# Attention and feed-forward block: order of steps 0, 1, 3 and 4 on three engines, three staging places, turned exponentials stored without gaps

## The chip, the cores and the metric

One core of one Trainium2 chip runs the whole program. The metric is the device time of one execution in microseconds (us). Three executions of the kernel before took 1145.62, 1148.97 and 1149.92 us; their median is 1148.97 us. Besides its compute engines (TensorE, in the profile PE and PEld; VectorE, DVE; ScalarE, ACT; GpSimd, POOL) the core has a queue processor SP that issues DMA transfers. ACT issues some too.

## The reference

Input is x [4, 1024, 128] in fp32. One layer of causal attention with 16 heads of 64, then layer norm, then a small gated feed-forward (RWKV channel mix), then layer norm again:

```python
q, k, v = heads(x @ Wq), heads(x @ Wk), heads(x @ Wv)
s = einsum('bhid,bhjd->bhij', q * 64 ** -0.5, k)
p = where(causal_mask, 0.0, exp(s - max(s)))
out = (p @ v) / (sum(p) + 1e-8)
x = layernorm(x + out @ Wo + bo)
xr, xk = mu_r * x + (1 - mu_r) * x_prev, mu_k * x + (1 - mu_k) * x_prev
x = layernorm(x + sigmoid(xr @ W_r) * (relu(xk @ W_k) ** 2 @ W_v))
```

## The kernel before, in words

**Pairs and steps.** Work goes by pairs of heads: 4 batches times 8 pairs are 32 pairs p. A pair has 8 steps t, one for each tile of 128 query rows. In step t TensorE computes the scores of tile t for head a = 0 and a = 1 (L758), against all 1024 keys, 12 matmuls in all. q and k are kept as a high and a low part (fp32r), hence three products each. DVE takes a head's scores out of PSUM with the scale and the row's minimum of the negated values (`evacuate`, L585). POOL masks the diagonal block (`mask`, L340). ACT takes the exponential with its row sum (`exp_of`, L434). `tile` is a ring of four slots, so that the evacuation of step t waits until the exponentials of step t - 2 have been turned.

**Turning.** The values product needs the exponentials transposed. Tiles 0 to 3 are turned by TensorE one step later (`turn_tile` of PE, L771) into a PSUM bank, and ACT copies them from there to `pt` (`take_turned`, L472 and L479). Tiles 0 and 1 have one such turn for both heads; tiles 2 and 3 have two, one a head. Tiles 4 to 7 are turned in 32 x 32 blocks by DVE one step later (`turn_tile` of DVE, L596) into `stage`, and SP moves the blocks to `pt` with 16 transfers a unit (`move`, L290), where a unit is two tiles. Tile 7 is turned in step 0 of the next pair.

**The values.** `values(p, k)` (L808) multiplies `pt` by v: k = 0 (units 0 and 1) in step 7 of its own pair, k = 1 (unit 2) in step 5 and k = 2 (unit 3) in step 6 of the next pair. I call them pv0, pv1 and pv2. ACT copies the result out (`take_values`, L457), POOL multiplies it by the reciprocal row sums (`norm`, L347), TensorE multiplies by Wo (`project_out`, L819), ACT copies (`take_out`, L462) and POOL adds to y (`add_out`, L354). The reciprocals go from DVE (`recips_of`, step 0) through DRAM (`column_recips`, ACT's queue, L485, step 0) and are spread over 64 partitions each by two more transfers (`spread_recips`, L492, step 1) into `rb`.

**Projections.** In steps 0 to 3 TensorE computes the four parts of q and k of the next pair (`qk_of`, L694), ACT copies each to one of two halves of `x1t` (`take_qk`, L441), and POOL splits it into the high and low part one step later (`split`, L332 and L334). v comes in steps 0 and 1 (`v_of`, L703; `take_v`, L447). In six pairs there are also four transposes of x for the next batch in step 1.

**Order and waits.** Each engine has one hand-written program order: the loops over p and t at L356 (POOL), L495 (ACT), L636 (DVE) and L836 (PE). An engine never goes past an instruction that waits. Three double PSUM banks `ps_s` serve the scores. All else of TensorE shares two banks `ps_x`, given out in turn by the list of `users_of_banks`: a user waits (`drained`) until the user two places before it has been copied out. In step 4 of POOL come mask(4, 0), mask(4, 1), split 3; in step 3 come mask(3, 0), mask(3, 1), norm(p - 1, 0), split 2.

Of the kernel before, what the change touches and what calls it, by code (L numbers as in the profile page):

```python
# [10 lines left out]
P = 128  # L11
# [18 lines left out]
UNIT_COLS = [(2 * u + 2) * 32 for u in range(UNITS)]  # L30
UNIT_AT = [16 * sum(UNIT_COLS[:u]) for u in range(UNITS)]
# [41 lines left out]
def users_of_banks(p, t):  # L73
    users = []
    turned = [("quad", p, TURN_AT[t], n) for n in range(len(TURNED_IN[TURN_AT[t]]))
              ] if t in TURN_AT and p < ALL_PAIRS else []
    if t == 0 and 1 < p:
        users.append(("out", p - 2, 1))
    if t in V_AT and p < ALL_PAIRS:
        users.append(("v", p // 2, 2 * (p % 2) + V_AT[t]))  # L80
    users += turned[0:1]
    if t in QK_AT and p + 1 < ALL_PAIRS:
        users.append(("qk", p + 1, QK_AT[t]))
    if t == OUT0_AT and 0 < p <= ALL_PAIRS:
# [28 lines left out]
def build(nc, x, wq, wkv, wo, bo, w_r, w_k, w_v, mu_r, mu_k, out):  # L113
    r_dram = nc.dram_tensor("recips", [2, 2, N], F32).ap()

    with ExitStack() as ctx:
# [21 lines left out]
        stage = [sb(f"stage{n}", [P, 16 * UNIT_COLS[2 + n]]) for n in range(2)]  # L138
        pt = sb("pt", [P, 16 * sum(UNIT_COLS)])
# [4 lines left out]
        full = [x1t[:, 1:1 + HALF], x1t[:, 1 + HALF:1 + N]]  # L144
# [17 lines left out]
        def stage_unit(u):  # L162
            return stage[u - 2][:, :].rearrange("p (x b c) -> p x b c", x=4, b=4)

        def pt_unit(u):
            return pt[:, UNIT_AT[u]:UNIT_AT[u] + 16 * UNIT_COLS[u]].rearrange("p (x a c) -> p x a c", x=4, a=4)

        idle = pt[:, UNIT_AT[3]:UNIT_AT[3] + 4 * N]  # L170
# [36 lines left out]
        s_gaps = sem("s_gaps")  # L207
# [50 lines left out]
        def _(sp):  # L258
# [19 lines left out]
            def move(p, u):  # L278

                if p == 0 and u == 2:  # L280
                    sp.wait_ge(s_gaps, 2)
                    sp.wait_ge(f_wt, 1)
                if p == 0 and u == 3:
                    sp.wait_ge(s_wlo, 3)
                    sp.wait_ge(s_w0lo, 3)
                at_least(sp, s_pv, 3 * (p - 1) + u)
                sp.wait_ge(s_turned, 8 * p + 4 * (u - 2) + 4)
                for a in range(4):
                    for b in range(4):
                        sp.dma_start(pt_unit(u)[32 * b:32 * b + 32, :, a, :], stage_unit(u)[32 * a:32 * a + 32, :, b, :]  # L290
                                     ).then_inc(s_moved[u - 2], 16)
# [11 lines left out]
        def _(pool):  # L303
# [9 lines left out]
            for n in range(2):  # L313
                pool.memset(stage[n][:, :], 0.0).then_inc(s_gaps, 1)


# [7 lines left out]
            def split(p, n):  # L324
                what, c = QK[n]
                dst = qs if what == "q" else ks
                hi, lo = (dst[:, p % 2, h, c * HALF:(c + 1) * HALF] for h in (0, 1))
                done = 4 * (p - 1) + n

                at_least(pool, s_scores, SLOTS * (p - 1))  # L330
                pool.wait_ge(s_full, done + 1)
                pool.tensor_copy(hi, full[n % 2]).then_inc(s_qkhi, 1)  # L332
                pool.wait_ge(s_qkhi, done + 1)
                pool.tensor_tensor(lo, full[n % 2], hi.bitcast(F32), ALU.subtract).then_inc(s_qklo, 1)  # L334
# [38 lines left out]
        def _(act):  # L373
# [63 lines left out]
            def take_qk(p, n):  # L437
                done = 4 * (p - 1) + n
                act.wait_ge(s_proj, done + 1)
                at_least(act, s_qklo, done - 1)  # L440
                act.activation(full[n % 2], ps_x[BANK["qk", p, n]][:, :], ACT.Copy).then_inc(s_full, 1)  # L441
# [23 lines left out]
            def take_turned(p, t, n):  # L465
# [5 lines left out]
                if t == 0:  # L471
                    act.activation(pt_unit(0)[:, 0::2, :, 0:32],  # L472
                                   bank[:, 0:2 * P].rearrange("p (x a i) -> p x a i", x=2, a=4), ACT.Copy
                                   ).then_inc(s_pt, 1)
                    return
                for m, a in enumerate(heads):
                    cols = bank[:, m * (t + 1) * P:(m + 1) * (t + 1) * P].rearrange("p (j a i) -> p j a i", a=4, i=32)
                    place = pt_unit(t // 2)[:, 2 * a + t % 2, :, 0:32 * (t + 1)].rearrange("p a (j i) -> p j a i", i=32)
                    act.activation(place, cols, ACT.Copy).then_inc(s_pt, 1)  # L479
# [15 lines left out]
            for p in range(ALL_PAIRS + 1):  # L495
                for t in range(TILES):
# [52 lines left out]
        def _(dve):  # L549
# [38 lines left out]
            def turn_tile(p, t, a):  # L588
# [4 lines left out]
                if p == 0 and t == 4 and a == 0:  # L593
                    dve.wait_ge(s_gaps, 2)
                dve.wait_ge(s_exp, SLOTS * p + 2 * t + a + 1)
                dve.transpose(stage_unit(u)[:, 2 * a + t % 2, :, 0:32 * (t + 1)],  # L596
# [88 lines left out]
        def _(pe):  # L685
# [106 lines left out]
            def values(p, k, units):  # L792
# [7 lines left out]
                for u in units:  # L800
                    cols = (u % 2) * 2 * P
                    final = 2 * u + 1
                    for j in range(final + 1):

                        second = j == final
                        for a in range(2):
                            moving = pt_unit(u)[:, 2 * a + second:2 * a + 2, :, 32 * j:32 * j + 32]
                            ins = mm(bank[a * DH:(a + 1) * DH, cols + second * P:cols + 2 * P],  # L808
# [108 lines left out]
```

## Time and profile before

| what | value |
|---|---|
| median of three runs | 1148.97 us (1145.62 to 1149.92) |
| profiled execution, its own time | 1145.66 us |
| its span (first to last instruction) | 1143.9 us |
| granted TensorE clock, mean | 0.982 (1.00 from 100 to 1000 us) |
| busy: PE, PEld | 1042.7 us (91%), 675.9 us (59%) |
| busy: DVE, ACT, POOL | 924.4 us (81%), 735.7 us (64%), 565.8 us (49%) |
| packets of SP's queue | 157984, 123.60 MB |
| packets of ACT's queue | 14400, 17.44 MB |

The profile is of one execution. Busy shares are averages; an engine at 91% may still wait at a few places in each pair, and the timeline of one pair shows where. A start time is counted from the start of the span.

### The profile page before, as it was taken

How to read it: one execution, taken by the hardware profiler on the slowest of the kernel's cores; microseconds unless marked ns; L12 is line 12 of the kernel's file. 1: busy time of each engine (PE TensorE's matmuls, PEld its weight loads, DVE VectorE, ACT ScalarE, POOL GpSimd, SP SyncE). 2: the span in 40 equal slices, each digit the busy share in tenths (PEclk: the TensorE clock that was granted, in tenths of full speed). 3: DMA queues.
4: the chain of work that ended last, by engine and by line, in shares of the span. 5: the costliest groups of instructions: out<-in, count | busy, mean ns of one | idle time of the engine just before them, and what ended most of it. 6: DMA issues, size and time to landing. Idle time of an engine off the chain costs nothing.

```text
span 1143.9 us, 21976 instructions
## 1 busy us (share of the span) xinstructions
PE 1042.7 (91%) x7411; PEld 675.9 (59%) x7411; DVE 924.4 (81%) x1588; ACT 735.7 (64%) x1666; POOL 565.8 (49%) x904
## 2 busy tenths in 40 slices
PE   7899999999999999999999999999999999987653
PEld 5566666666666665666666666666666666654432
DVE  5888888888888887888888888888887878887497
ACT  5766666666666676666676766666666666665354
POOL 7355555554555555545555555454555555443100
PEclk9999999999999999999999999999999999999887
DMA  5365566665556666655655666555556666556411
GB/s 154 82 131 125 129 129 146 149 135 126 120 111 128 133 139 148 143 119 117 129 125 125 134 148 148 126 127 114 125 125 131 144 148 141 120 114 136 83 38 37
DMA packets 172497, 142.44 MB, mean 125 GB/s; under 512 B 26849, under 2 KB 167905, under 8 KB 172385
## 3 DMA queue, kind: packets, MB, share of 16 engines
q1 hardware_dynamic: 157984, 123.60, 49.7%
q10 hardware_dynamic: 14400, 17.44, 6.8%
q8 instruction: 59, 0.97, 0.4%
q14 instruction: 54, 0.43, 0.1%
HBM read 21.17 MB, written 2.36 MB: 21 GB/s over the span
## 4 chain that ended last, share of the span: by engine, by line
PE 45%; DVE 23%; issue 12%; POOL 10%; DMA 5%; ACT 2%; SPq 2%; ACTq 1%; DVEq 0%; POOLq 0%
PE ps_s L758 18%; PE ps_x L808 17%; DVE tile L585 12%; DVE stage L596 6%; POOL ot L347 4%; DMA rb<-recips 4%; PE ps_x L819 4%; POOL tile L340 2%; POOL qs L334 2%; PE ps_x L694 2%; PE ps_x L771 2%; SPq L290 2%; PE ps_x L703 1%; POOL qs L332 1%; DVE stats L611 1%
## 5 line engine op out<-in xcount | busy, mean ns | idle before, releaser
L585 DVE TENSOR_SCALAR_CACHE_REDUCE tile<-ps_s 128x1024 f32<-128x1024 f32 x512 | 604.5, 1217 | 175.3 <-PE ps_s L758 173.9
L434 ACT ACTIVATE tile<-tile,neg_max 128x640 f32<-128x640 f32 (+7 forms) x512 | 394.3, 773 | 178.9 <-POOL tile L340 175.2
L758 PE MATMUL ps_s<-ks,qs 64*128 64x512 f32 x3072 | 426.0, 409 | 9.1 <-DVE tile L585 7.0
L340 POOL TENSOR_SCALAR_AFFINE_SELECT tile<-tile 128x128 f32<-128x128 f32 x512 | 148.2, 292 | 426.2 <-DVE tile L585 424.6
L758 PEld LDWEIGHTS ps_s<-ks,qs 64*128 64x128 f32 x3072 | 270.2, 185 | 116.1 <-DVE tile L585 39.3
L808 PE MATMUL ps_x<-pt,vs 128*64 128x256 f32 (+1 forms) x2560 | 270.4, 362 | 2.8 <-DMA pt<-stage 2.8
L596 DVE STREAM_TRANSPOSE stage<-tile 128x640 f32<-128x640 f32 (+3 forms) x256 | 249.7, 1014 | 0.0
L808 PEld LDWEIGHTS ps_x<-pt,vs 128*64 128x64 f32 x2560 | 173.6, 137 | 111.2 <-issue 37.7
L694 PE MATMUL ps_x<-xs,ws 128*128 128x512 f32 x381 | 121.7, 428 | 15.2 <-ACT vs L447 14.5
L347 POOL TENSOR_TENSOR ot<-ot,rb 128x512 f32<-128x512 f32 x64 | 99.2, 1550 | 66.3 <-ACT ot L457 56.1
L771 PE MATMUL ps_x<-ident,tile 128*128 128x128 f32 x640 | 113.8, 284 | 11.9 <-ACT tile L434 10.4
L771 PEld LDWEIGHTS ps_x<-ident,tile 128*128 128x128 f32 x640 | 69.8, 140 | 83.8 <-issue 58.0
L479 ACT ACTIVATE pt<-ps_x 128x256 f32<-128x256 f32 (+2 forms) x192 | 90.6, 489 | 31.7 <-PE ps_x L771 29.0
L441 ACT ACTIVATE x1t<-ps_x 128x512 f32<-128x512 f32 x124 | 74.5, 600 | 55.8 <-PE ps_x L694 34.5
L434 ACT ACTIVATION_READ_ACCUMULATOR tile<-tile,neg_max 128x1 f32 x512 | 97.2, 190 | 0.0
L819 PE MATMUL ps_x<-ot,wos 128*128 128x512 f32 x128 | 73.0, 652 | 25.6 <-POOL ot L347 25.6
L354 POOL TENSOR_TENSOR y<-y,ot 128x512 f32<-128x512 f32 x64 | 82.9, 1295 | 7.1 <-ACT ot L462 7.1
L694 PEld LDWEIGHTS ps_x<-xs,ws 128*128 128x128 f32 x381 | 62.8, 191 | 34.1 <-ACT vs L447 21.9
L334 POOL TENSOR_TENSOR qs<-x1t,qs 128x512 fp32r<-128x512 f32 x62 | 79.5, 1282 | 5.3
L334 POOL TENSOR_TENSOR ks<-x1t,ks 128x512 fp32r<-128x512 f32 x62 | 78.9, 1273 | 5.1
L462 ACT ACTIVATE ot<-ps_x 128x512 f32<-128x512 f32 x64 | 38.2, 597 | 48.3 <-PE ps_x L819 48.3
L703 PEld LDWEIGHTS ps_x<-ws,xs 128*128 128x128 f32 x384 | 49.8, 188 | 28.7 <-ACT ot L457 16.2
(73 smaller groups left out, 528.9 us busy)
## 6 DMA issues: line engine op xcount, KB each, us to landing
pt<-stage SPq DMA_DIRECT2D x512, 128.0 KB, 4.6
pt<-stage SPq DMA_DIRECT2D x512, 96.0 KB, 2.2
rb<-recips ACTq DMA_DIRECT2D x64, 256.0 KB, 5.0
out<-y SPq DMA_DIRECT2D x4, 512.0 KB, 3.2
y<-in_L_attn_x SPq DMA_DIRECT2D x3, 512.0 KB, 8.7
pt<-in_L_attn_Wkv SPq DMA_DIRECT2D x2, 384.0 KB, 6.9
pt<-in_L_attn_x SPq DMA_DIRECT2D x2, 256.0 KB, 4.3
wos<-in_L_attn_Wo SPq DMA_DIRECT2D x1, 512.0 KB, 7.1
```

Of the source, the lines that this page charges most:

```text
L334: pool.tensor_tensor(lo, full[n % 2], hi.bitcast(F32), ALU.subtract).then_inc(s_qklo, 1)
L340: pool.affine_select(out=block_of, in_=block_of, compare_op=ALU.is_ge, fill=fill, base=0, pattern=[[-1, P]], channel_multiplier=1).then_in ...
L347: pool.tensor_tensor(cols, cols, rb[:, :].rearrange("p (i t) -> p t i", t=TILES)[:, 4 * c:4 * c + 4, :], ALU.mult).then_inc(s_norm, 1)
L434: act.activation(cols, cols, ACT.Exp, bias=neg_max[:, at:at + 1], scale=-1.0, accum_out=sums[:, p % 2, a, t:t + 1]).then_inc(s_exp, 1)
L479: act.activation(place, cols, ACT.Copy).then_inc(s_pt, 1)
L585: dve.tensor_scalar(tile[:, at, :], ps_s[scores_at(p, t, a)][:, :], -SCALE, None, ALU.mult, ALU.min, accum_out=neg_max[:, at:at + 1]).then ...
L596: dve.transpose(stage_unit(u)[:, 2 * a + t % 2, :, 0:32 * (t + 1)], tile[:, slot_of(p, t, a), 0:(t + 1) * P].rearrange("p (j b k) -> p b j ...
L694: ins = mm(bank, ws[:, "qk".index(what), wh, r * P:(r + 1) * P], xs[:, b % XSLOTS, xh, c * HALF:(c + 1) * HALF], start=(m == 0), stop=(m = ...
L758: ins = mm(ps_s[scores_at(p, t, a)][:, c * HALF:(c + 1) * HALF], qs[rows, p % 2, qh, t * P:(t + 1) * P], ks[rows, p % 2, kh, c * HALF:(c + ...
L771: ins = turn(ps_x[BANK[unit]][:, at:at + P], tile[:, slot_of(p, t, a), j * P:(j + 1) * P], ident[:, :])
L808: ins = mm(bank[a * DH:(a + 1) * DH, cols + second * P:cols + 2 * P], vs[:, p // 2 % 2, j, p % 2, a * DH:(a + 1) * DH], moving, start=(j = ...
L819: mm(ps_x[BANK[unit]][:, :], wos[:, p % PAIRS, :], ot[:, c * HALF:(c + 1) * HALF], start=True, stop=True).then_inc(s_out, 1)
```

## The change

It has four parts.

1. **Storage.** `stage` and `pt` held four slots a unit, each as wide as the unit's wider tile. Now the narrower tile has its own width: a head's rows are (4u + 3) * 32 wide, both heads lie one behind the other, and the place of (tile, head) comes from `place_of`. A transfer of SP moves 32 runs (2816 bytes each for unit 2, 3840 for unit 3) where it moved 128 runs (768 and 1024 bytes). The gaps no longer exist, so the two memsets of `stage` by POOL and the semaphore for them go.
2. **Staging.** ACT's copy of part n of q and k goes to one of three places (n = 0 and 3 share one), and its wait on POOL's splits is relaxed to match.
3. **Order on PE and ACT.** Step 1: the turn of tile 0 comes before v. Step 4: the second turn of tile 3 comes before `project_out`. On ACT the second `take_turned` of steps 3 and 4 now stands between the two exponentials of the step, `take_out(p - 1, 0)` goes from step 4 to step 5, and `spread_recips` goes before the exponentials of step 1. The list of bank users changes with PE's order.
4. **Order on DVE.** The turn of tile 7, head 1, goes from the end of step 0 to between the two evacuations of step 1.

```diff
-UNIT_COLS = [(2 * u + 2) * 32 for u in range(UNITS)]
-UNIT_AT = [16 * sum(UNIT_COLS[:u]) for u in range(UNITS)]
+HEAD_COLS = [(4 * u + 3) * 32 for u in range(UNITS)]
+UNIT_COLS = [2 * cols for cols in HEAD_COLS]
+UNIT_AT = [4 * sum(UNIT_COLS[:u]) for u in range(UNITS)]
...
+    users += turned[0:1]
     if t in V_AT and p < ALL_PAIRS:
         users.append(("v", p // 2, 2 * (p % 2) + V_AT[t]))
-    users += turned[0:1]
     if t in QK_AT and p + 1 < ALL_PAIRS:
         users.append(("qk", p + 1, QK_AT[t]))
+    users += turned[1:]
     if t == OUT0_AT and 0 < p <= ALL_PAIRS:
         users.append(("out", p - 1, 0))
-    users += turned[1:]
...
-        full = [x1t[:, 1:1 + HALF], x1t[:, 1 + HALF:1 + N]]
+        full2 = sb("full2", [P, HALF])
+        full = [x1t[:, 1:1 + HALF], x1t[:, 1 + HALF:1 + N], full2[:, :], x1t[:, 1:1 + HALF]]
...
+        def place_of(t, a):
+            at = a * HEAD_COLS[t // 2] + t % 2 * 32 * t
+            return slice(at, at + 32 * (t + 1))
...
             def move(p, u):
-                    sp.wait_ge(s_gaps, 2)
...
-                        sp.dma_start(pt_unit(u)[32 * b:32 * b + 32, :, a, :], stage_unit(u)[32 * a:32 * a + 32, :, b, :]
+                        sp.dma_start(pt_unit(u)[32 * b:32 * b + 32, a, :], stage_unit(u)[32 * a:32 * a + 32, b, :]
                                      ).then_inc(s_moved[u - 2], 16)
...
-            for n in range(2):
-                pool.memset(stage[n][:, :], 0.0).then_inc(s_gaps, 1)
...
             def take_qk(p, n):
-                at_least(act, s_qklo, done - 1)
+                at_least(act, s_qklo, done - {0: 0, 1: 3, 2: 3, 3: 2}[n])
... ACT, for t in range(TILES):
+                    if t in TURN_AT and p < ALL_PAIRS:
+                        take_turned(p, TURN_AT[t], 0)
                     if t in V_AT and p < ALL_PAIRS:
                         take_v(p // 2, 2 * (p % 2) + V_AT[t])
-                    if t in TURN_AT and p < ALL_PAIRS:
-                        take_turned(p, TURN_AT[t], 0)
                     if t in QK_AT and p + 1 < ALL_PAIRS:
                         take_qk(p + 1, QK_AT[t])
-                    if t == OUT0_AT and 0 < p:
+                    if t == OUT0_AT + 1 and 0 < p:
                         take_out(p - 1, 0)
-                    if t in TURN_AT and p < ALL_PAIRS and len(TURNED_IN[TURN_AT[t]]) > 1:
-                        take_turned(p, TURN_AT[t], 1)
...
+                    if t == 1 and p > 0:
+                        spread_recips(p - 1)
                     if p < ALL_PAIRS:
                         exp_of(p, t, 0)
+                    if t in TURN_AT and p < ALL_PAIRS and len(TURNED_IN[TURN_AT[t]]) > 1:
+                        take_turned(p, TURN_AT[t], 1)
+                    if p < ALL_PAIRS:
                         exp_of(p, t, 1)
                     if t == 0 and p > 0:
                         column_recips(p - 1)
-                    if t == 1 and p > 0:
-                        spread_recips(p - 1)
... DVE, for t in range(TILES):
                     if p < ALL_PAIRS:
                         evacuate(p, t, 0)
+                    if t == 1 and p > 0:
+                        turn_tile(p - 1, TILES - 1, 1)
+                    if p < ALL_PAIRS:
                         evacuate(p, t, 1)
...
                         turn_tile(q, u, 0)
-                        turn_tile(q, u, 1)
+                        if u < TILES - 1:
+                            turn_tile(q, u, 1)
... PE, for t in range(TILES):
+                    if t in TURN_AT and p < ALL_PAIRS:
+                        turn_tile(p, TURN_AT[t], 0)
                     if t in V_AT and p < ALL_PAIRS:
                         v_of(p // 2, 2 * (p % 2) + V_AT[t])
-                    if t in TURN_AT and p < ALL_PAIRS:
-                        turn_tile(p, TURN_AT[t], 0)
                     if t in QK_AT and p + 1 < ALL_PAIRS:
                         qk_of(p + 1, QK_AT[t])
+                    if t in TURN_AT and p < ALL_PAIRS and len(TURNED_IN[TURN_AT[t]]) > 1:
+                        turn_tile(p, TURN_AT[t], 1)
                     if t == OUT0_AT and 0 < p:
                         project_out(p - 1, 0)
-                    if t in TURN_AT and p < ALL_PAIRS and len(TURNED_IN[TURN_AT[t]]) > 1:
-                        turn_tile(p, TURN_AT[t], 1)
```

## Rows read from the trace of the kernel before

**Rows 1.** Waits from 47 to 1010 us: engine line <- releaser: us in total, times, longest.

```profile
PE ps_x L694 <- ACT vs L447: 14.0, 30, 0.5
PE ps_x L819 <- POOL ot L347: 12.3, 30, 1.3
PE ps_x L771 <- ACT tile L434: 9.8, 34, 0.4
```

**Rows 2.** Timeline of one pair, TensorE: start us, us, line, operation [idle before].

```profile
635.67 0.96 PE L694 MATMUL ps_x<-xs,ws 128*128 128x512 f32 x3 [0.47 <-ACT vs L447]
...
638.15 0.92 PE L771 MATMUL ps_x<-ident,tile 128*128 128x128 f32 x4
...
639.70 1.65 PE L758 MATMUL ps_s<-ks,qs 64*128 64x512 f32 x12
...
644.92 0.63 PE L771 MATMUL ps_x<-ident,tile 128*128 128x128 f32 x4 [0.32 <-ACT tile L434]
645.80 1.13 PE L819 MATMUL ps_x<-ot,wos 128*128 128x512 f32 x2 [0.25 <-POOL ot L347]
...
648.89 2.60 PE L808 MATMUL ps_x<-pt,vs 128*64 128x256 f32 x24
```

**Rows 3.** The same stretch, weight loads of TensorE (PEld).

```profile
638.62 0.20 PEld L771 LDWEIGHTS ps_x<-ident,tile 128*128 128x128 f32 x2 [0.28 <-ACT tile L434]
```

**Rows 4.** The same pair, VectorE.

```profile
630.30 1.18 DVE L585 TENSOR_SCALAR_CACHE_REDUCE tile<-ps_s 128x1024 f32<-128x1024 f32 x1
...
631.42 1.22 DVE L585 TENSOR_SCALAR_CACHE_REDUCE tile<-ps_s 128x1024 f32<-128x1024 f32 x1
...
632.56 0.17 DVE L602 TENSOR_SCALAR sums_eps<-sums 128x16 f32<-128x16 f32 x1
632.83 0.25 DVE L606 RECIPROCAL recips_sb<-sums_eps 128x16 f32<-128x16 f32 x1
633.00 2.31 DVE L596 STREAM_TRANSPOSE stage<-tile 128x1024 f32<-128x1024 f32 x2
...
636.35 1.22 DVE L585 TENSOR_SCALAR_CACHE_REDUCE tile<-ps_s 128x1024 f32<-128x1024 f32 x1
...
662.52 1.19 DVE L585 TENSOR_SCALAR_CACHE_REDUCE tile<-ps_s 128x1024 f32<-128x1024 f32 x1
```

**Rows 5.** The same pair, GpSimd.

```profile
637.65 0.29 POOL L340 TENSOR_SCALAR_AFFINE_SELECT tile<-tile 128x128 f32<-128x128 f32 x1 [0.85 <-DVE tile L585]
...
643.92 0.29 POOL L340 TENSOR_SCALAR_AFFINE_SELECT tile<-tile 128x128 f32<-128x128 f32 x1 [0.67 <-DVE tile L585]
644.18 1.56 POOL L347 TENSOR_TENSOR ot<-ot,rb 128x512 f32<-128x512 f32 x1
...
647.60 0.54 POOL L340 TENSOR_SCALAR_AFFINE_SELECT tile<-tile 128x128 f32<-128x128 f32 x2
```

**Rows 6.** The same pair, ScalarE and its queue (ACTq).

```profile
637.97 0.51 ACT L434 ACTIVATE tile<-tile,neg_max 128x256 f32<-128x256 f32 x1 [0.22 <-POOL tile L340]
638.03 0.46 ACTq L492 DMA_DIRECT2D rb<-recips  x1
...
638.53 0.62 ACTq L492 DMA_DIRECT2D rb<-recips  x1
...
647.46 0.60 ACT L479 ACTIVATE pt<-ps_x 128x512 f32<-128x512 f32 x1
647.96 0.82 ACT L434 ACTIVATE tile<-tile,neg_max 128x640 f32<-128x640 f32 x1
```

**Rows 7.** VectorE after the last pair, operations that wait for the one before them.

```profile
1085.32 1.27 DVE L674 TENSOR_TENSOR tile<-tile,ps_x 128x512 f32<-128x512 f32 x2
1086.63 1.23 DVE L677 TENSOR_TENSOR tile<-tile 128x1024 f32<-128x1024 f32 x1
```

**Rows 8.** All spreading transfers L492, from issue to landing.

```profile
DMA to landing us min/median/max: 3.6/5.0/6.5
```

**Rows 9.** TensorE after the last pair.

```profile
1070.68 3.46 PE L808 MATMUL ps_x<-pt,vs 128*64 128x256 f32 x32 [2.79 <-DMA pt<-stage]
```

More of the change, by code:

```diff
@@ L29 @@
 UNITS = TILES // 2
-UNIT_COLS = [(2 * u + 2) * 32 for u in range(UNITS)]
-UNIT_AT = [16 * sum(UNIT_COLS[:u]) for u in range(UNITS)]
+HEAD_COLS = [(4 * u + 3) * 32 for u in range(UNITS)]
+UNIT_COLS = [2 * cols for cols in HEAD_COLS]
+UNIT_AT = [4 * sum(UNIT_COLS[:u]) for u in range(UNITS)]
+PT_COLS = 4 * sum(UNIT_COLS)
 MOVED = 16 * 16
@@ L137, in build @@
         recips = sb("recips_sb", [P, 2, 2, TILES])
-        stage = [sb(f"stage{n}", [P, 16 * UNIT_COLS[2 + n]]) for n in range(2)]
-        pt = sb("pt", [P, 16 * sum(UNIT_COLS)])
+        stage = [sb(f"stage{n}", [P, 4 * UNIT_COLS[2 + n]]) for n in range(2)]
+        pt = sb("pt", [P, PT_COLS])
         ot = sb("ot", [P, N])
@@ L162, in stage_unit @@
         def stage_unit(u):
-            return stage[u - 2][:, :].rearrange("p (x b c) -> p x b c", x=4, b=4)
+            return stage[u - 2][:, :].rearrange("p (b c) -> p b c", b=4)
         def pt_unit(u):
-            return pt[:, UNIT_AT[u]:UNIT_AT[u] + 16 * UNIT_COLS[u]].rearrange("p (x a c) -> p x a c", x=4, a=4)
-        idle = pt[:, UNIT_AT[3]:UNIT_AT[3] + 4 * N]
+            return pt[:, UNIT_AT[u]:UNIT_AT[u] + 4 * UNIT_COLS[u]].rearrange("p (a c) -> p a c", a=4)
+        def place_of(t, a):
+            at = a * HEAD_COLS[t // 2] + t % 2 * 32 * t
+            return slice(at, at + 32 * (t + 1))
+        idle = pt[:, PT_COLS - 4 * N:PT_COLS]
         x_raw = [idle[:, 0:N]] + [y[:, b * N:(b + 1) * N] for b in range(1, B)]
@@ L206, in build @@
         s_pt = sem("s_pt")
-        s_gaps = sem("s_gaps")
         s_moved = [sem(f"s_moved{u}") for u in range(2)]
@@ L331, in split @@
                 pool.wait_ge(s_full, done + 1)
-                pool.tensor_copy(hi, full[n % 2]).then_inc(s_qkhi, 1)
+                pool.tensor_copy(hi, full[n]).then_inc(s_qkhi, 1)
                 pool.wait_ge(s_qkhi, done + 1)
-                pool.tensor_tensor(lo, full[n % 2], hi.bitcast(F32), ALU.subtract).then_inc(s_qklo, 1)
+                pool.tensor_tensor(lo, full[n], hi.bitcast(F32), ALU.subtract).then_inc(s_qklo, 1)
             def mask(p, t, a):
@@ L439, in take_qk @@
                 act.wait_ge(s_proj, done + 1)
-                at_least(act, s_qklo, done - 1)
-                act.activation(full[n % 2], ps_x[BANK["qk", p, n]][:, :], ACT.Copy).then_inc(s_full, 1)
+                at_least(act, s_qklo, done - {0: 0, 1: 3, 2: 3, 3: 2}[n])
+                act.activation(full[n], ps_x[BANK["qk", p, n]][:, :], ACT.Copy).then_inc(s_full, 1)
             def take_v(i, n):
@@ L471, in take_turned @@
                 if t == 0:
-                    act.activation(pt_unit(0)[:, 0::2, :, 0:32],
+                    act.activation(pt_unit(0).rearrange("p a (x c) -> p x a c", x=2)[:, :, :, 0:32],
                                    bank[:, 0:2 * P].rearrange("p (x a i) -> p x a i", x=2, a=4), ACT.Copy
@@ L477, in take_turned @@
                     cols = bank[:, m * (t + 1) * P:(m + 1) * (t + 1) * P].rearrange("p (j a i) -> p j a i", a=4, i=32)
-                    place = pt_unit(t // 2)[:, 2 * a + t % 2, :, 0:32 * (t + 1)].rearrange("p a (j i) -> p j a i", i=32)
+                    place = pt_unit(t // 2)[:, :, place_of(t, a)].rearrange("p a (j i) -> p j a i", i=32)
                     act.activation(place, cols, ACT.Copy).then_inc(s_pt, 1)
@@ L592, in turn_tile @@
                     at_least(dve, s_moved[u - 2], MOVED * p)
-                if p == 0 and t == 4 and a == 0:
-                    dve.wait_ge(s_gaps, 2)
                 dve.wait_ge(s_exp, SLOTS * p + 2 * t + a + 1)
-                dve.transpose(stage_unit(u)[:, 2 * a + t % 2, :, 0:32 * (t + 1)],
+                dve.transpose(stage_unit(u)[:, :, place_of(t, a)],
                               tile[:, slot_of(p, t, a), 0:(t + 1) * P].rearrange("p (j b k) -> p b j k", b=4, k=32)
@@ L803, in values @@
                     for j in range(final + 1):
-                        second = j == final
                         for a in range(2):
-                            moving = pt_unit(u)[:, 2 * a + second:2 * a + 2, :, 32 * j:32 * j + 32]
-                            ins = mm(bank[a * DH:(a + 1) * DH, cols + second * P:cols + 2 * P],
+                            at = a * HEAD_COLS[u]
+                            if j < final:
+                                both = pt_unit(u)[:, :, at:at + 2 * 32 * final].rearrange("p a (t c) -> p t a c", t=2)
+                                moving = both[:, :, :, 32 * j:32 * j + 32]
+                            else:
+                                moving = pt_unit(u)[:, :, at + 32 * (final + j):at + 32 * (final + j) + 32]
+                            ins = mm(bank[a * DH:(a + 1) * DH, cols + (j == final) * P:cols + 2 * P],
                                      vs[:, p // 2 % 2, j, p % 2, a * DH:(a + 1) * DH], moving,
```

## The prediction

> **What bounds the kernel now.** I first read the waits between 47 and 1010 us, the stretch with nothing but pairs in it [rows 1]. TensorE has three labelled waits, each about once a pair: for ACT's copy of v ahead of the second part of q and k, 0.47 us (14.0 us in 30); for an exponential ahead of the turn of tile 3, 0.3 us (9.8 us in 34); for POOL's `norm` ahead of `project_out`, 0.4 us on the mean (12.3 us in 30) and 1.3 us at most. Together 36.1 us. The change aims its new order at exactly these.
>
> Then I read the timeline of one pair on every engine. It lasts 32.22 us, the distance of two first evacuations, 630.30 and 662.52 [rows 4]. The three waits stand in it at 635.67, 644.92 and 645.80 [rows 2]. There is a fourth that the TensorE rows don't label. The turn of tile 1 (four matmuls) takes 0.92 us from 638.15, while the four of tile 3 take 0.63 us [rows 2]; the weight loads show why: the second head's load starts at 638.62 after 0.28 us of waiting for ACT's exponential [rows 3]. This one decides much of what follows, so I follow it back. The exponential of tile 1, head 1, runs from 637.97 to 638.48 [rows 6]; it waited for the mask at 637.65 to 637.94 [rows 5]; that waited for the evacuation from 636.35 to 637.57 [rows 4]. VectorE had worked without a gap up to there since the evacuations of step 7, through the turns of tile 6, both evacuations of step 0, the reciprocals, both turns of tile 7 (633.00 to 635.31) and the first evacuation of step 1 [rows 4]. So the pair closes a loop: scores of step 7, VectorE's unbroken run, mask, exponential, turn of tile 1, and then TensorE from the third part of q and k (scores of step 3 at 639.70) to the scores of step 7 again, with 0.32 and 0.25 us of waits on the way [rows 2].
>
> **Step 1, turn before v.** The turn of tile 0 needs exponentials that are done by then, the bank that the second part of q and k needs is then the one of the turn, and its copy runs beside v. The 0.47 us wait goes [rows 2]. But TensorE then only arrives 0.47 us sooner at the turn of tile 1, whose second half waits for VectorE's run, not for TensorE. Worth 0 on the loop: what was waited at 635.67 is waited at 638.62.
>
> **VectorE's new order.** It puts the evacuation of step 1, head 0, ahead of the turn of tile 7, head 1. The sum of work up to the second evacuation is the same. What is new: each evacuation reuses the ring slot that the turn right before it read, so each now waits for the end of its predecessor. Plain successors overlap: the evacuation from 630.30 ends at 631.48 and the next starts at 631.42, 0.06 us sooner [rows 4]. With a wait for the one before, VectorE starts after its end: 0.04 us after it behind a long operation (1086.59 to 1086.63 [rows 7]), 0.10 us after it behind the short sum (632.73 to 632.83 [rows 4]). So one wait costs 0.10 or 0.16 us, two cost 0.20 or 0.32 us, and 0 if both hide behind something else. The turn is a long operation, so I take 0.20 us, and call this delay of everything behind the run **d**. The Trainium skill speaks against a price here: VectorE: DVE Perf Modes, section The DRAIN you can't avoid, says that a semaphore after each VectorE instruction costs nothing extra. By it d is 0, and the sum below is 6 us less.
>
> **Three staging places.** ACT's last copy of q and k no longer waits for POOL's split, so the exponential of tile 3, head 0, comes some 0.5 us sooner, and TensorE's 0.32 us wait at 644.92 [rows 2] goes.
>
> **Step 4, second turn before `project_out`.** `norm` was 0.25 us late [rows 2]; now the turn (about 0.6 us) stands before it. But the exponential of head 1 now has the copy of the turn of tile 2 ahead of it on ACT, and I find some 0.3 us of wait for it before that turn. By this the scores of step 5 start about where they did. It drops out of the sum by the next point.
>
> **ACT's new order in step 4 makes a new wait.** Here is the term that decides. pv1 in step 5 needs the bank of the user two places before. That was `project_out`, copied out early. In the new list it is the second turn of tile 3, and its copy stands on ACT behind the exponential of tile 4, head 0. That exponential waits for mask(4, 0), and on POOL this stands behind mask(3, 1), norm(p - 1, 0) and split 2. Before, this was harmless, since ACT had copied everything ahead of that exponential. The rows give the chain as it is now: mask(3, 1) at 643.92, norm 644.18 to 645.74, after split 2 mask(4, 0) from 647.60 [rows 5], the exponential from 647.96, ACT free at 648.78 [rows 6]. The copy takes 0.60 us [rows 6], so TensorE could begin pv1 at about 649.42, and it began at 648.89 [rows 2]: 0.53 us later, plus d, because mask(3, 1) hangs on the scores of step 3 and these on VectorE's run. TensorE has nothing else to do in that time, and the whole loop behind pv1 (scores 6, pv2, scores 7, VectorE's run) is unbroken, so the pair grows by 0.53 + d = 0.73 us. It holds for the 30 pairs that have both a `norm` and a split: 30 * 0.73 = 21.9 us.
>
> **`spread_recips` sooner.** It was issued at 638.03 and 638.53 [rows 6], behind the exponentials of step 1; now it goes right behind the copy of the second part of q and k, at about 636.1. In some pairs the transfers landed too late for `norm`. Had every pair waited 0.27 us at `project_out`, 30 would make 8.1 us; the rows show 12.3 [rows 1], so lateness costs 4.2 us, and it goes. The landing takes at most 6.5 us from the second issue [rows 8], so all is there by 643.6, ahead of 644.18 plus d. On ACT's queue the two issues take 0.46 and 0.62 us [rows 6] and now stand ahead of the exponential of head 0; they are over by 637.3, before the mask of head 1 is done. Cost 0, except in the six pairs with x, at most 0.5 us each (3 us, in the range).
>
> **Transfers with a quarter of the runs.** Within the pairs the waits show none for these transfers; only after the last pair does TensorE wait for one, 2.79 us [rows 9]. The change can take 0 to 2.79 us off that; I take 0.7 us, since `take_out` now stands behind ACT's feed-forward copies there and pv2 needs it. The turn of tile 7, head 1, ends some 1.2 us later (one evacuation, [rows 4]), and SP's start on unit 3 follows it. What hides this is the time until pv2, which itself moves 0.73 us on; if there were no slack at all, 0.5 us a pair would show, 15 us in all, the high end of the range. I take 0.
>
> **The rest.** Without the memsets POOL waits for the weights anyway: 0. Transposes, copies and pv matmuls keep their shapes; the strides alone change: 0. `take_out` in step 5 is not waited for: pv2 uses its bank over 2 us later.
>
> **The sum.** Profiled execution 1145.66 us + 21.9 - 4.2 - 0.7 = 1162.7 us. The median before lies 3.3 us above the profiled execution, so the forecast for the median is 1166 us. With d = 0 it is 1160, with d = 0.32 and the pairs with x at their worst 1173.
>
> **Rivals.** *All three waits are given back and pv1 doesn't wait* (faster). The mechanism is the turn of tile 1: if its 0.28 us were not set by VectorE's run, everything from step 2 on would move up by 0.47 us, and with the other two waits 36.1 us [rows 1] go: 1113 us. It decides from the point where mask(4, 0) starts 1.5 us sooner after step 3 than in [rows 5]. Against it speak the unbroken VectorE and the in-order POOL. Chance 0.07. *The new wait at pv1 is not there, the rest as above*: the pair keeps its length and only 4.2 + 0.7 us and about 1.5 us go: 1143 us, at the bound between faster and same. Chance 0.08. *The spreading transfers get slower* (slower still): they now travel beside fuller SP packets and closer to unit 3's. If they land more than 8.3 us after the first issue instead of up to 7.0 (6.5 plus the 0.50 between the issues), `norm` is late in every pair, and each 0.5 us past that costs 15 us, being on the chain through POOL: 1181 us. Beside this mechanism the Trainium skill (DMA: Bandwidth & Descriptors, section Queues, rings and completion order) says that an engine takes turns between queues packet by packet, by which larger SP packets would take a larger share from the spreading ones; it names no time for this. Chance 0.08. That the storage change does nothing at all is part of the forecast, for it carries 0.7 us of it.
>
> **How the numbers follow.** The forecast has 0.77. A measurement tells from no change what is over about 0.5%, 5.7 us here: below 1143.2 faster, above 1154.7 slower. Faster: 0.07 and half of the 0.08, 0.11. Same: the other half, and 0.04 for a low end of the forecast at which the new wait is only half as long and d is 0 (1152 us, and 1149 if the median lies no higher than the profiled execution), 0.08. Slower 0.81. The range takes in this low end, 1160 to 1173, and the slow rival up to its first 0.5 us: 1149 to 1180 us. What it leaves out is the two quick rivals (0.15) and the rest of the slow one.
>
> **What would show it.** Right: TensorE's pv1 has a new wait for ACT's copy (L479's successor), about 0.8 us, 30 times, and a pair lasts 33.0 us; the wait for the v copy is gone, but the one of the weight load in the turn of tile 1 has grown from 0.28 to about 1 us; the waits at 644.92 and for `norm` are gone; VectorE starts 0.04 us or more after its predecessor's end in both evacuations of step 1; SP's queue has under 60000 packets. Wrong: pairs of 32 us or less, pv1 without a wait, or `norm` waiting for its transfers in most pairs.

## The result

The changed kernel takes 1159.77 us (median of 4 runs, 1159.46 to 1161.08), the kernel before 1147.8 us in the runs by then: 1.0107 times the time, with a 95% interval of 1.0084 to 1.013. It is slower, as forecast; the forecast was 1166 us in a range of 1149 to 1180.

First the page of the kernel after (busy times and SP's queue), which answers to the table before:

```profile
span 1158.1 us, 21972 instructions
...
PE 1043.6 (90%) x7411; PEld 671.2 (58%) x7411; DVE 929.9 (80%) x1588; ACT 741.1 (64%) x1666; POOL 562.2 (49%) x902
...
q1 hardware_dynamic: 59680, 115.21, 43.0%
```

TensorE has the work it had, 1043.6 against 1042.7 us; the span grew by 14.2 us. So this is waiting. Where TensorE waits, after, in the stretch of the pairs (47 to 1020 us; the columns are those of [rows 1]). L776 is now the turns, L817 the values, L828 `project_out`:

```profile
PE ps_x L776 <- ACT tile L435: 28.1, 55, 1.0
...
PE ps_x L817 <- ACT pt L481: 19.4, 29, 0.7
...
PE ps_x L828 <- ACT pt L481: 6.0, 30, 0.5
```

The waits for v's copy and for `norm` of [rows 1] are gone from TensorE's matmuls. The wait for exponentials ahead of turns has grown from 9.8 to 28.1 us and has moved from the turn of tile 3 to that of tile 1. Two waits are new: 19.4 us ahead of the values, 0.7 us in each of 29 pairs, and 6.0 us for the bank of `project_out`, 0.2 us a pair. One pair on TensorE, from 645 us on (scores L763, projections L699), to be laid beside [rows 2]:

```profile
645.37 1.66 PE L763 MATMUL ps_s<-ks,qs 64*128 64x512 f32 x12
647.44 0.41 PE L776 MATMUL ps_x<-ident,tile 128*128 128x128 f32 x2 [0.41 <-ACT tile L435]
648.43 0.44 PE L776 MATMUL ps_x<-ident,tile 128*128 128x128 f32 x2 [0.58 <-ACT tile L435]
...
649.49 1.66 PE L763 MATMUL ps_s<-ks,qs 64*128 64x512 f32 x12
...
654.33 1.31 PE L776 MATMUL ps_x<-ident,tile 128*128 128x128 f32 x8
655.83 1.10 PE L828 MATMUL ps_x<-ot,wos 128*128 128x512 f32 x2 [0.18 <-ACT pt L481]
656.85 1.65 PE L763 MATMUL ps_s<-ks,qs 64*128 64x512 f32 x12
659.20 2.16 PE L817 MATMUL ps_x<-pt,vs 128*64 128x256 f32 x18 [0.69 <-ACT pt L481]
```

The pair began at 639.80. Read as times within the pair: scores of step 3 at 9.69 us (before: 9.40), pv1 at 19.40 (before: 18.59). VectorE, then POOL, then ACT of the same pair show why (L588 evacuation, L597 turn in blocks, L341 mask, L348 `norm`, L335 the split, L435 exponential, L481 copy):

```profile
642.50 1.19 DVE L597 STREAM_TRANSPOSE stage<-tile 128x1024 f32<-128x1024 f32 x1
643.72 1.23 DVE L588 TENSOR_SCALAR_CACHE_REDUCE tile<-ps_s 128x1024 f32<-128x1024 f32 x1
...
644.87 1.24 DVE L597 STREAM_TRANSPOSE stage<-tile 128x1024 f32<-128x1024 f32 x1
646.14 1.22 DVE L588 TENSOR_SCALAR_CACHE_REDUCE tile<-ps_s 128x1024 f32<-128x1024 f32 x1
```

```profile
653.73 0.30 POOL L341 TENSOR_SCALAR_AFFINE_SELECT tile<-tile 128x128 f32<-128x128 f32 x1 [0.85 <-DVE tile L588]
653.99 1.56 POOL L348 TENSOR_TENSOR ot<-ot,rb 128x512 f32<-128x512 f32 x1
...
656.19 1.28 POOL L335 TENSOR_TENSOR ks<-full,ks 128x512 fp32r<-128x512 f32 x1
657.41 0.54 POOL L341 TENSOR_SCALAR_AFFINE_SELECT tile<-tile 128x128 f32<-128x128 f32 x2
```

```profile
657.74 0.83 ACT L435 ACTIVATE tile<-tile,neg_max 128x640 f32<-128x640 f32 x1 [2.06 <-POOL tile L341]
...
658.57 0.58 ACT L481 ACTIVATE pt<-ps_x 128x512 f32<-128x512 f32 x1
```

ACT was idle for 2.06 us, with the copy that TensorE needed next in its program, behind an exponential that waited for POOL. The copy ends at 659.15 and pv1 starts at 659.20. Over the kernel: the 30 pairs from 1 to 30 take 991.5 us against 973.7 (+17.8), the first pair 0.9 less, the last 0.7 less, and what follows the last evacuation 2.1 less; these give the 14.2 us, with the start 0.1 later. An undisturbed pair (one without a late transfer and without transposes of x), by its first evacuations, lasts 33.02 us against 32.22.

### The profile page after: what moved, and what is told of

It is laid out like the page before. It is cut to its first block, busy times and chain, and to the rows that moved or that the text cites. A ratio compares the mean times of both kernels' runs of the same rounds, so it can differ in the third digit from the quotient of the medians.

```text
span 1158.1 us, 21972 instructions
## 1 busy us (share of the span) xinstructions
PE 1043.6 (90%) x7411; PEld 671.2 (58%) x7411; DVE 929.9 (80%) x1588; ACT 741.1 (64%) x1666; POOL 562.2 (49%) x902
## 3 DMA queue, kind: packets, MB, share of 16 engines
q1 hardware_dynamic: 59680, 115.21, 43.0%
## 4 chain that ended last, share of the span: by engine, by line
PE 34%; DVE 23%; issue 22%; POOL 14%; ACT 4%; SPq 2%; DMA 1%; DVEq 0%; POOLq 0%; ACTq 0%
PE ps_x L817 17%; PE ps_s L763 13%; DVE tile L588 11%; DVE stage L597 7%; POOL ot L348 4%; POOL tile L341 4%; ACT tile L435 2%; POOL ks L335 2%; PE ps_x L699 2%; SPq L295 2%; POOL ks L333 1%; ACT pt L481 1%; POOL qs L335 1%; PE ps_x L776 1%; DVE stats L612 1%
## 5 line engine op out<-in xcount | busy, mean ns | idle before, releaser
L588 DVE TENSOR_SCALAR_CACHE_REDUCE tile<-ps_s 128x1024 f32<-128x1024 f32 x512 | 606.0, 1220 | 190.8 <-PE ps_s L763 188.5
L435 ACT ACTIVATE tile<-tile,neg_max 128x640 f32<-128x640 f32 (+7 forms) x512 | 394.8, 772 | 253.7 <-POOL tile L341 235.2
L763 PE MATMUL ps_s<-ks,qs 64*128 64x512 f32 x3072 | 425.3, 409 | 6.7 <-DVE tile L588 4.8
L341 POOL TENSOR_SCALAR_AFFINE_SELECT tile<-tile 128x128 f32<-128x128 f32 x512 | 148.2, 295 | 444.3 <-DVE tile L588 441.7
L763 PEld LDWEIGHTS ps_s<-ks,qs 64*128 64x128 f32 x3072 | 268.9, 185 | 132.4 <-issue 62.1
L817 PE MATMUL ps_x<-pt,vs 128*64 128x256 f32 (+1 forms) x2560 | 272.1, 363 | 21.1 <-ACT pt L481 20.0
L597 DVE STREAM_TRANSPOSE stage<-tile 128x640 f32<-128x640 f32 (+3 forms) x256 | 253.6, 1020 | 0.1
L817 PEld LDWEIGHTS ps_x<-pt,vs 128*64 128x64 f32 x2560 | 174.5, 137 | 132.4 <-ACT pt L481 32.9
L776 PE MATMUL ps_x<-ident,tile 128*128 128x128 f32 x640 | 117.6, 289 | 31.2 <-ACT tile L435 30.2
L776 PEld LDWEIGHTS ps_x<-ident,tile 128*128 128x128 f32 x640 | 66.1, 140 | 105.0 <-issue 68.6
L348 POOL TENSOR_TENSOR ot<-ot,rb 128x512 f32<-128x512 f32 x64 | 100.0, 1562 | 55.4 <-ACT ot L459 49.8
L699 PE MATMUL ps_x<-xs,ws 128*128 128x512 f32 x381 | 121.3, 427 | 0.2
L481 ACT ACTIVATE pt<-ps_x 128x256 f32<-128x256 f32 (+2 forms) x192 | 89.4, 483 | 36.1 <-PE ps_x L776 36.0
L435 ACT ACTIVATION_READ_ACCUMULATOR tile<-tile,neg_max 128x1 f32 x512 | 96.1, 188 | 0.0
L828 PE MATMUL ps_x<-ot,wos 128*128 128x512 f32 x128 | 72.1, 645 | 17.5 <-POOL ot L348 11.4
L335 POOL TENSOR_TENSOR qs<-x1t,qs 128x512 fp32r<-128x512 f32 x62 | 79.7, 1285 | 5.3
L699 PEld LDWEIGHTS ps_x<-xs,ws 128*128 128x128 f32 x381 | 62.8, 191 | 12.5 <-ACT ot L464 4.8
L443 ACT ACTIVATE x1t<-ps_x 128x512 f32<-128x512 f32 x93 | 55.9, 601 | 20.8 <-PE ps_x L699 16.2
L708 PE MATMUL ps_x<-ws,xs 128*128 128x256 f32 x384 | 62.0, 297 | 0.1
L449 ACT ACTIVATE vs<-ps_x 128x512 f32<-128x512 f32 x64 | 38.3, 599 | 15.8 <-PE ps_x L708 12.5
```

The costliest lines, as they stand in the source:

```text
L335: pool.tensor_tensor(lo, full[n], hi.bitcast(F32), ALU.subtract).then_inc(s_qklo, 1)
L341: pool.affine_select(out=block_of, in_=block_of, compare_op=ALU.is_ge, fill=fill, base=0, pattern=[[-1, P]], channel_multiplier=1).then_in ...
L348: pool.tensor_tensor(cols, cols, rb[:, :].rearrange("p (i t) -> p t i", t=TILES)[:, 4 * c:4 * c + 4, :], ALU.mult).then_inc(s_norm, 1)
L435: act.activation(cols, cols, ACT.Exp, bias=neg_max[:, at:at + 1], scale=-1.0, accum_out=sums[:, p % 2, a, t:t + 1]).then_inc(s_exp, 1)
L588: dve.tensor_scalar(tile[:, at, :], ps_s[scores_at(p, t, a)][:, :], -SCALE, None, ALU.mult, ALU.min, accum_out=neg_max[:, at:at + 1]).then ...
L597: dve.transpose(stage_unit(u)[:, :, place_of(t, a)], tile[:, slot_of(p, t, a), 0:(t + 1) * P].rearrange("p (j b k) -> p b j k", b=4, k=32) ...
```

## The experiments

Eleven kernels ran. A pair's length is given for the undisturbed pairs, as the distance between their first evacuations. "Changed" and "before" name the two kernels. Where a diff shows one engine's part alone, the text names the others.

**The copy put first again (a_copy_first).** The changed kernel, ACT's step 4 alone:

```diff
+                    if t == 4 and p < ALL_PAIRS:
+                        take_turned(p, 3, 1)
...
                         exp_of(p, t, 0)
-                    if t in TURN_AT and p < ALL_PAIRS and len(TURNED_IN[TURN_AT[t]]) > 1:
+                    if t == 3 and p < ALL_PAIRS:
                         take_turned(p, TURN_AT[t], 1)
```

> The changed kernel with one thing put back: on ACT, the copy of the second turn of tile 3 stands ahead of both exponentials of step 4 again. Theory (pv1 waits for that copy, 0.7 us in each of 30 pairs): the wait of TensorE before pv1 goes, a pair falls from 33.02 to 32.3 us, the execution from 1159.8 to about 1138 us. Rival (the time is lost elsewhere: in VectorE's two new waits or in fuller transfers, and pv1's wait only shows it): pairs stay within 0.2 us of 33.0 and the execution above 1153 us.

Measured: 1138.77 us, 0.9916 of before (0.9895 to 0.9936); pairs of 32.26 us. TensorE's pv1 (L819 here) follows the scores without a wait, while the exponential of tile 4 still waits for its mask, now with nothing behind it that matters. TensorE, then ACT:

```profile
643.22 1.67 PE L765 MATMUL ps_s<-ks,qs 64*128 64x512 f32 x12
644.82 2.60 PE L819 MATMUL ps_x<-pt,vs 128*64 128x256 f32 x24
```

```profile
641.45 1.25 ACT L481 ACTIVATE pt<-ps_x 128x512 f32<-128x512 f32 x2 [0.22 <-PE ps_x L778]
644.11 0.84 ACT L435 ACTIVATE tile<-tile,neg_max 128x640 f32<-128x640 f32 x1 [1.41 <-POOL tile L341]
```

One line moved on ACT is worth 21 us; without it the change would have been faster than the kernel before.

**VectorE's old order (a_dve_back).**

```diff
                         evacuate(p, t, 0)
-                    if t == 1 and p > 0:
-                        turn_tile(p - 1, TILES - 1, 1)
...
                         turn_tile(q, u, 0)
-                        if u < TILES - 1:
-                            turn_tile(q, u, 1)
+                        turn_tile(q, u, 1)
```

> The changed kernel with VectorE's old order: both turns of tile 7 in step 0. Theory (two waits for the predecessor put 0.29 us on VectorE's unbroken run, and the pair grows by just this): pairs of 32.73 us, 1151 us. Rival (the evacuation put first lets TensorE go on sooner, so that taking it back costs as much as the waits): pairs of 33.0 us or more, 1159 us or more.

Measured: 1154.28 us, 1.0052 of before (1.0035 to 1.007); pairs of 32.71 us. The time is 3 us above the expected one: the pair is as expected, but eight pairs of the profiled run lasted 0.3 to 0.7 us longer, and its last pair 2.0 us longer than that of the changed kernel. TensorE still waits at pv1 (L814), and now also for VectorE's first evacuation of step 1, ahead of the scores of step 2 (L760):

```profile
PE ps_x L814 <- ACT pt L481: 19.2, 29, 0.7
PE ps_s L760 <- DVE tile L588: 14.4, 25, 0.9
```

**Both together (a_copy_dve).** The two edits above in one kernel.

> Both put back together. Theory: the two terms sit one behind the other on the same loop, so they add; TensorE's waits ahead of the turn of tile 3 and for norm stay away; pairs of 32.0 us, about 1129 us, faster than both kernels. Rival (with the wait at pv1 gone, the next wait is POOL's norm or an exponential, and holds the pair where it was before the change): 32.2 us a pair, 1136 us.

Measured: 1131.78 us, 0.9857 of before (0.9837 to 0.9876); pairs of 31.97 us. The terms add: the copy alone took 0.76 us off the pair of 33.02 us and VectorE's order alone 0.31, which makes 31.95 us, 0.02 from the pair measured. This fits two terms on one loop, one behind the other.

**Step 4 alone (b_step4).** The kernel before, with the second turn ahead of `project_out` on TensorE and in the bank list, its copy between ACT's exponentials, and `take_out` in step 5 (ACT's part is shown):

```diff
-                    if t == OUT0_AT and 0 < p:
+                    if t == OUT0_AT + 1 and 0 < p:
                         take_out(p - 1, 0)
...
                         exp_of(p, t, 0)
+                    if t == 4 and p < ALL_PAIRS:
+                        take_turned(p, TURN_AT[t], 1)
+                    if p < ALL_PAIRS:
                         exp_of(p, t, 1)
```

> The kernel before with step 4 of the change alone: TensorE's second turn of tile 3 ahead of project_out, its copy between ACT's exponentials, take_out in step 5. Theory: this alone makes pv1 wait; chain mask(3, 1), norm, split 2, mask(4, 0), exponential, copy gives pv1 0.53 us later than before, pairs of 32.75 us, and more in the pairs whose spreading transfers are late; 1148 + 16 = 1164 us. Rival (only together with VectorE's new order is the copy late): pairs of 32.2 us or less, 1143 to 1148 us.

Measured: 1161.63 us, 1.0115 of before (1.0091 to 1.0139); pairs of 32.72 us, where 32.75 was worked out from the rows of before. This part by itself is as costly as the whole change. Late pairs reach 34.2 us, since a late `norm` is now on the way to pv1: in the two longest POOL waits 0.81 and 1.46 us for the spreading transfers ahead of it, and TensorE 0.88 us ahead of pv1.

**POOL's splits later (a_split_late).** The other end of the same chain; ACT's order stays as changed.

```diff
-SPLIT_AT = {1: 0, 2: 1, 3: 2, 4: 3}
+SPLIT_AT = {1: 0, 2: 1, 4: 2, 5: 3}
```

> The changed kernel with POOL's splits 2 and 3 one step later, so that mask(4, 0) follows norm at once. ACT's order stays as changed: the copy of tile 3's second turn behind the exponential of tile 4. Theory (the copy is late because of norm and split 2 ahead of mask(4, 0) on POOL): without the 2 us of split 2 the exponential comes in time, pv1 no longer waits, pairs of 32.3 us and 1138 us, like the run with the copy put first. Rival (the exponential itself, or TensorE's waits for the copies, set pv1 whatever POOL does): pairs of 32.7 us or more, 1150 us or more.

Measured: 1137.64 us, 0.9905 of before (0.9881 to 0.993); pairs of 32.27 us. With mask(4, 0) right behind `norm` the wait at pv1 vanishes without any change on ACT or TensorE. That the copy was late because of POOL is shown from both sides.

**The storage alone (b_storage).** The kernel before with part 1 of the change, as in its diff.

> The kernel before with the storage change alone: no gaps, 32 runs a transfer, no memsets. Theory: within the pairs the transfers are hidden, so pairs keep 32.2 us and only the wait for the last transfer at the end shrinks, by 0.7 to 2.8 us: 1145 to 1147 us. Rival (larger packets on SP's queue take engine time from the spreading transfers, and norm waits longer in the pairs where they are late): 1150 us or more, and spreading transfers over 7 us from the first issue.

Measured: 1144.94 us, 0.9976 of before (0.9961 to 0.999), 12 runs against 23. The pairs keep their 32.2 us. From the start of the last evacuation on, the profile is 2.3 us shorter than that of before, 93.4 against 95.7 us, and most of this is TensorE's wait for the last transfer, 1.01 us where before had 2.79 [rows 9]:

```profile
1073.26 3.46 PE L812 MATMUL ps_x<-pt,vs 128*64 128x256 f32 x32 [1.01 <-DMA pt<-stage]
```

A quarter of the runs hardly shortens SP's part, one issue takes 0.59 us instead of 0.61 (medians; b_storage has the same median as the changed kernel, whose lines stand here). First before, then changed (duration in ns, min/median/max, and landing in us):

```profile
L290 SPq DMA_DIRECT2D pt<-stage x1024: 585/607/2074, 41.0 to 1067.1; - x171
...
DMA to landing us min/median/max: 2.2/2.5/5.8
```

```profile
L295 SPq DMA_DIRECT2D pt<-stage x1024: 507/591/1903, 40.5 to 1082.9; - x171
...
DMA to landing us min/median/max: 2.0/2.4/5.6
```

The rival is not borne out: the time is below 1150 us, and the spreading transfers took 5.97 us on the mean from the first issue to the last landing in both kernels. The longest took 7.4 us here against 7.0, so that a single later one is not excluded. One pair of this profile lasted 34.9 us; its cause stays open.

**Turn before v alone (b_step1).** Part 3's step 1 on the kernel before, on TensorE, ACT and in the bank list:

```diff
+                    if t in TURN_AT and p < ALL_PAIRS:
+                        turn_tile(p, TURN_AT[t], 0)
                     if t in V_AT and p < ALL_PAIRS:
                         v_of(p // 2, 2 * (p % 2) + V_AT[t])
-                    if t in TURN_AT and p < ALL_PAIRS:
-                        turn_tile(p, TURN_AT[t], 0)
```

> The kernel before with the turn of tile 0 ahead of v in step 1 alone. Theory (the turn of tile 1 waits for VectorE's run, whatever TensorE does before it): the 0.47 us wait ahead of the second part of q and k goes and comes back as a longer wait ahead of scores or of the turn's second half; pairs of 32.2 us, 1147 to 1148 us. Rival (TensorE gains it for good): pairs of 31.75 us, 1133 us.

Measured: 1145.58 us, 0.9982 of before (0.9968 to 0.9995); undisturbed pairs of 32.2 us. The wait for v's copy, 14.0 us in [rows 1], is gone, and this one has come:

```profile
PE ps_s L758 <- DVE tile L585: 14.4, 26, 0.6
```

It moved, as expected, and its sum changed by less than 0.5 us. The 30 pairs of the profile are 3.4 us shorter all the same. Some 2.7 us of this come from five of the six pairs with x, which fell from between 32.9 and 33.3 us to between 32.3 and 32.8. In these five the new wait is missing: the transposes of x stand where it would be.

**Spreading transfers first, alone (b_spread).** The kernel before with

```diff
+                    if t == 1 and p > 0:
+                        spread_recips(p - 1)
                     if p < ALL_PAIRS:
                         exp_of(p, t, 0)
                         exp_of(p, t, 1)
...
-                    if t == 1 and p > 0:
-                        spread_recips(p - 1)
```

> The kernel before with the spreading transfers issued ahead of the exponentials of step 1 alone. Theory: norm no longer waits for a transfer in any pair and the pairs that lasted over 32.3 us for that reason fall to 32.2; worth 4 us, 1143 to 1144 us. Rival (they only meet other traffic and land as late, or ACT's exponentials are held up by the two issues): 1148 us or more.

Measured: 1155.68 us, 1.0068 of before (1.0049 to 1.0087); pairs of 32.6 us and more. The theory missed: it had 4 us faster, and the kernel is 8 us slower. The rival named the cause, exponentials held up by the two issues, but gave no size. ACT's rows tell the cost, in a pair that began at 636.24:

```profile
642.64 1.15 ACTq L492 DMA_DIRECT2D rb<-recips  x2
643.83 0.51 ACT L434 ACTIVATE tile<-tile,neg_max 128x256 f32<-128x256 f32 x1 [0.66 <-issue]
...
644.34 0.49 ACT L434 ACTIVATE tile<-tile,neg_max 128x256 f32<-128x256 f32 x1
```

The two issues keep ACT's queue for 1.15 us, from 6.40 to 7.55 us in the pair. They begin beside a copy, and behind it ACT is idle for 0.66 us. The second exponential then starts at 8.10 us; in [rows 6] it starts at 637.97, 7.67 us into its pair. It is the one that TensorE's turn of tile 1 waits for.

**The same with the turn first (b_step1_spread).** The two edits above in one kernel.

> The kernel before with two parts: the turn ahead of v in step 1, and the spreading transfers ahead of the exponentials of step 1. Theory on why the second part alone cost 8 us (its two issues take 1.15 us of ACT's queue and begin at 6.40 us in the pair, so the second exponential starts 0.4 us late): with the turn first they begin at 5.71, end before the mask of head 1, and cost nothing; the late transfers are gone; pairs of 32.2 us, 1142 us. Rival (earlier spreading transfers disturb something else, as SP's issues or POOL's norm): pairs of 32.5 us, 1153 us.

Measured: 1141.65 us, 0.9939 of before (0.9918 to 0.9961); pairs of 32.2 us, and none of them waits for a spreading transfer. With the projection 0.7 us sooner the issues end before the mask of head 1, and cost nothing. So this order is good only behind the other.

**Projection ahead of the turn (a_swap2).** On top of a_copy_first: in step 2 TensorE, ACT and the bank list take the third part of q and k first (TensorE's part is shown).

```diff
-                    if t in TURN_AT and p < ALL_PAIRS:
+                    if t in TURN_AT and t != 2 and p < ALL_PAIRS:
                         turn_tile(p, TURN_AT[t], 0)
...
                         qk_of(p + 1, QK_AT[t])
+                    if t == 2 and p < ALL_PAIRS:
+                        turn_tile(p, 1, 0)
```

> The changed kernel with the copy of the second turn of tile 3 ahead of the exponentials of step 4, and with the third part of q and k ahead of the turn of tile 1 in step 2 (TensorE, its copies on ACT and the bank list). Theory (the turn of tile 1 waits for the end of VectorE's run while TensorE has other work it could do): the projection fills the wait, scores of step 3 start 0.7 us sooner in the pair; pairs of 31.55 us, 1117 us. Rival (behind it POOL's masks and splits, or the wait for norm, hold step 4 where it was): pairs of 32.2 us, 1137 us.

Measured: 1127.94 us, 0.9829 of before (0.9808 to 0.9851); pairs of 31.95 us, between the two. The scores of step 3 do start 0.7 us sooner, but TensorE then waits for the exponential of tile 2, whose mask stands behind split 0 on POOL. A part of the gain went into a new wait.

**And the splits later (a_swap2_late).** On top of that:

```diff
-SPLIT_AT = {1: 0, 2: 1, 3: 2, 4: 3}
+SPLIT_AT = {2: 0, 3: 1, 4: 2, 5: 3}
```

> The kernel with the copy first and the third projection ahead of the turn of tile 1, and with all four splits of POOL one step later. Theory (its pair of 31.95 us still holds 0.35 us of wait for the exponential of tile 2, which stands behind split 0 on POOL): mask(2, 0) comes right after its evacuation, the wait goes, pairs of 31.65 us, 1119 us. Rival (splits later make norm or the masks of steps 4 to 6 late instead): 31.95 us or more, 1128 us or more.

Measured: 1120.74 us, 0.9758 of before (0.9729 to 0.9786); pairs of 31.55 us. It beats both kernels. VectorE's old order was not tried on top of it. TensorE in one pair, where two waits of 0.3 us are left:

```profile
624.88 0.44 PE L783 MATMUL ps_x<-ident,tile 128*128 128x128 f32 x2 [0.29 <-ACT tile L438]
625.25 1.66 PE L770 MATMUL ps_s<-ks,qs 64*128 64x512 f32 x12
...
631.02 0.63 PE L783 MATMUL ps_x<-ident,tile 128*128 128x128 f32 x4 [0.27 <-ACT tile L438]
```

## Why the prediction was right, and where its sizes were off

**ACT's order in step 4** decided, as forecast. The wait at pv1 was put at 0.53 us plus d; the pair grew by 0.80 us, which is 0.53 plus a measured d of 0.29, less 0.02. a_copy_first, a_split_late and b_step4 show the chain at its end, in its middle, and alone. The signs that the prediction set came, with sizes near its own: the wait at pv1 is 0.69 us (about 0.8 was set), the pair 33.02 us, SP's queue 59680 packets, and the wait of the weight load in the turn of tile 1 went from 0.28 to 0.81 us (about 1 was set).

**VectorE's new order.** I took d as 0.20 us; it was 0.29. The second evacuation of step 1 starts 6.34 us into the pair, against 6.05 in [rows 4], and giving it back is worth 0.29 to 0.31 us a pair with or without the wait at pv1. The gap behind each predecessor is 0.03 us, where I had read 0.04 (the turn ends at 643.69, the evacuation starts at 643.72). But the overlap lost behind a turn is 0.08 us, not the 0.06 us that I read between two evacuations, as two lines of before show, the second turn of tile 7 and the evacuation behind it:

```profile
634.11 1.20 DVE L596 STREAM_TRANSPOSE stage<-tile 128x1024 f32<-128x1024 f32 x1
635.23 1.19 DVE L585 TENSOR_SCALAR_CACHE_REDUCE tile<-ps_s 128x1024 f32<-128x1024 f32 x1
```

The turn ends at 635.31, after the evacuation has begun. The two operations of this kind also last 0.04 us longer in the changed kernel (1.24 and 1.23 us), which makes 0.15 us for each wait. The Trainium skill (VectorE: DVE Perf Modes, The DRAIN you can't avoid) has a semaphore after each VectorE instruction cost nothing extra. For an evacuation or turn that waits for the one before it this does not hold here: two such waits cost 0.29 us. The measurement decides.

**Step 1.** Right that the 0.47 us would not stay. After the change it is found ahead of both halves of the turn of tile 1, 0.41 and 0.58 us; in b_step1, without VectorE's new order, ahead of the scores of step 2.

**Staging and the turn before `project_out`.** The waits of 0.32 and 0.25 us went. The three staging places had no run of their own. But ACT's wait for the split ahead of its copy of q and k, 19.4 us in 30 pairs before, is gone in the changed kernel, and the runs without the three places keep TensorE's wait for the exponential ahead of the turn of tile 3 (b_step4 9.5 us, b_storage 9.8). In a_copy_first the pair is 32.26 us all the same: its scores of step 5 start where they did, because 0.29 us of d, the longer wait at the second turn and 0.19 us for the bank of `project_out` took their place. That bank wait I had not costed.

**Late transfers and x.** I gave 4.2 us for the late ones, and left 0 to 3 us of loss for the pairs with x. The 30 pairs grew by 17.8 us, 6.2 less than 30 times 0.80. The late pairs are gone, and five of the six pairs with x, four of them 32.9 to 33.3 us before, now last the same 33.0 us as the others. In four of them TensorE's wait ahead of the turn of tile 1 is 0.4 us instead of 1.0: their transposes fall into the wait. So x was a gain, with its sign wrong in my bounds. That the 30 pairs came out at my 21.9 - 4.2 = 17.7 us is luck: the growth was put 2.1 us too low and what goes off it 2.0 us too low.

**Issues on ACT.** Costed at 0 in the change, and the pair shown bears it out: they delay the first exponential of step 1 (646.70), but the second (647.77), which the turn waits for last, waits for its mask. No pair but the last waits for a spreading transfer. From the first issue to the last landing they took 5.3 us on the mean and 6.1 at most, far from the 8.3 us of the slow rival. My 643.6 for the last landing does not follow from its terms: 636.1 + 0.50 + 6.5 is 643.1; nothing hangs on it. As a part by itself I had it wrong: 8 us slower instead of 4 us faster.

**The ends.** I took 0.7 us for the wait after the last pair. In the profiles 1.7 us of the 2.79 [rows 9] went, the last and the first pair are 0.7 and 0.9 us shorter, and I had costed those two at nothing. Of the 1.7 us, the storage alone gives about all (b_storage, 1.01 us left).

**From the profile to the median.** This step was off by the most. The profiled run took 1159.95 us, 2.7 us under my 1162.7, about what the ends gave beyond my 0.7 us. To this I added 3.3 us because the median before lay that much above its profiled run. But what spreads the runs of before (1145.6 to 1149.9 us) does not spread those of the changed kernel (1159.5 to 1161.1). Late spreading transfers may be a part of it, but not all: b_step1_spread, in whose profile none of the 30 pairs waits for one, still spreads from 1139.8 to 1143.1 us. The cause stays open.

## What to carry to other kernels

When an order of work moves a copy behind an instruction that waits, look up who gets the copy's buffer next; with banks handed out in turn, a swap of two users changes the wait of a third. Find the unbroken loop first: in this kernel a wait taken off TensorE outside of it came back within 3 us of time, while one line of ACT on it was worth 21 us. Try the parts one by one too: the earlier spreading transfers cost 8 us alone and won only behind the earlier turn, VectorE's new order cost 0.3 us a pair with and without the wait at pv1, and the sum hid a gain behind a loss.

## What the runs showed of the hardware

Two transfers issued from ACT's queue take 1.15 us of it, and ACT's next computation starts only behind them: in b_spread an exponential on the loop started 0.43 us later for it, pairs lasted 32.6 us instead of 32.2, and the kernel was 8 us slower. SP's issue of a transfer takes 0.59 us with 32 runs and 0.61 us with 128 (88 against 96 KB, 120 against 128 KB), so that a quarter of the runs saved 0.02 us. A wait of VectorE for its own predecessor cost about 0.15 us here (two of them 0.29 us a pair).
